# A DeepFM-with-CIN kernel: three fields by look-up, weight moves on two DMA queues, field terms folded into an existing product chunk

**Profiler page.** One profiled execution on the slowest core, in us unless ns is written; L12 is line 12 of the kernel. 1 busy time (PEld: TensorE's weight loads), 2 busy tenths in 40 slices (PEclk: granted clock), 3 DMA queues, 4 the chain that ended last, 5 costly groups with the idle time before them and its releaser, 6 DMA issues.

```text
span 603.6 us, 6880 instructions
## 1 busy us (share of the span) xinstructions
PE 496.2 (82%) x2476; PEld 417.6 (69%) x2476; DVE 335.2 (56%) x545; ACT 317.6 (53%) x642; POOL 373.5 (62%) x393
## 2 busy tenths in 40 slices
PE   0982002019999999999999999999999999999898
PEld 0980001016788888888888888888788888888786
DVE  6710002510385858576766758585857676675636
ACT  0010005401476758576666667676757576666763
POOL 6777777877777777777777777777777760000000
PEclk9996555555899999999999999999999999999989
DMA  8922222221222222222222222222222220000000
GB/s 263 206 19 39 34 33 33 26 11 8 8 7 8 8 8 8 9 7 8 8 7 8 8 9 9 7 8 8 8 8 8 8 7 0 2 0 2 0 1 2
DMA packets 21651, 12.94 MB, mean 21 GB/s; under 512 B 12844, under 2 KB 20721, under 8 KB 21361
## 3 DMA queue, kind: packets, MB, share of 16 engines
q0 software_dynamic: 12416, 3.40, 16.6%
q1 hardware_dynamic: 7789, 5.48, 3.6%
q10 hardware_dynamic: 1412, 3.61, 1.6%
HBM read 12.28 MB, written 0.19 MB: 21 GB/s over the span
## 4 chain that ended last, share of the span: by engine, by line
PE 77%; SPq 11%; DMA 5%; ACT 3%; DVE 2%; issue 1%; DVEq 0%
SPq L360 10%; PE ps_q L883 8%; PE ps_q L884 7%; PE ps_q L885 7%; PE ps_s L866 7%; PE ps_mlp L920 4%; PE ps_mlp L922 4%; PE ps_y L961 4%; PE ps_y L962 4%; PE ps_t L890 2%; PE ps_t L891 2%; PE ps_t L892 2%; PE ps_y L907 2%; PE ps_s L856 2%; DMA w<-cin_w 2%; PE ps_q L878 2%
## 5 line engine op out<-in xcount | busy, mean ns | idle before, releaser
L408 POOL DMA_INDIRECT emb<-rows,row_ix x388 | 373.2, 962 | 120.5 <-issue 117.9
L640 DVE TENSOR_TENSOR z_lo<-ps_s,z_hi 126x512 fp32r<-126x512 f32 (+2 forms) x192 | 132.4, 690 | 80.5 <-ACT ps_s L471 79.0
L466 ACT ACTIVATE z_hi<-ps_s 127x512 fp32r<-127x512 f32 (+2 forms) x192 | 114.3, 595 | 86.7 <-PE ps_s L866 86.5
L471 ACT ACTIVATE ps_s<-ps_s 127x512 f32<-127x512 f32 (+2 forms) x192 | 115.3, 600 | 0.0
L883 PE MATMUL ps_q<-z_lo,zw_hi 126*127 126x512 f32 (+2 forms) x192 | 85.4, 445 | 3.5 <-DVE z_lo L640 3.5
L866 PE MATMUL ps_s<-xt,pick 128*128 128x512 f32 (+1 forms) x192 | 75.9, 409 | 3.1 <-DVE xt L632 3.1
L884 PE MATMUL ps_q<-z_hi,zw_lo 126*127 126x512 f32 (+2 forms) x192 | 76.8, 400 | 0.0
L885 PE MATMUL ps_q<-z_hi,zw_hi 126*127 126x512 f32 (+2 forms) x192 | 76.4, 398 | 0.0
L632 DVE TENSOR_TENSOR xt<-ps_s,xt 52x512 fp32r<-52x512 f32 x32 | 21.9, 684 | 71.0 <-ACT xt L459 70.6
L856 PE MATMUL ps_s<-tables,by_pos 128*52 128x128 f32 x128 | 19.7, 282 | 48.1 <-ACT by_pos L451 48.1
L856 PEld LDWEIGHTS ps_s<-tables,by_pos 128*52 128x52 f32 x128 | 13.8, 108 | 52.3 <-issue 48.4
(11 more groups left out here) (163 smaller groups left out, 862.5 us busy)
## 6 DMA issues: line engine op xcount, KB each, us to landing
emb<-rows,row_ix POOLq DMA_INDIRECT x388, 3.0
w_space<-cin_w SPq DMA_DIRECT2D x1, 1664.0 KB, 12.2
w<-cin_w ACTq DMA_DIRECT2D x1, 1664.0 KB, 12.3
w_space<-rows ACTq DMA_DIRECT2D x2, 826.5 KB
m_raw<-mlp_w SPq DMA_DIRECT2D x2, 650.0 KB
m_raw<-mlp_w SPq DMA_DIRECT2D x1, 625.0 KB
tables<-weight_tables SPq DMA_DIRECT2D x1, 524.5 KB, 18.5
w<-y_scratch SPq DMA_DIRECT2D x26, 2.5 KB
```

The costliest lines, as they stand in the source:

```text
L408: pool.indirect_dma_start(emb[t % EMB][:, f, :], None, rows, bass.IndirectOffsetOnAxis(row_ix[:, t, f:f + 1], 0)).then_inc(gathered[t], 16)
L466: act.activation(z_hi[0:k, c, :], ps[0:k, :], ACT.Square)
L471: act.activation(ps[0:k, :], ps[0:k, :], ACT.Square).then_inc(hi_ready, 1)
L640: dve.tensor_tensor(z_lo[0:k, u % NC, :], ps_s[s_no(t, u) % RING][0:k, :], z_hi[0:k, u % NC, :].bitcast(F32), ALU.subtract).then_inc(lo_re ...
```

**Old kernel.**

| what | value |
|---|---|
| time, median of 3 runs | 606.95 us (605.67 to 607.83) |
| the profiled execution | 605.48 us, its span 603.6 us |
| TensorE busy / ScalarE / VectorE / GpSimd | 82% / 53% / 56% / 62% of the span |
| TensorE idle while the weight moves run | 48.1 us, to 97.2 us |
| first weight move issued, sums of the moved parts begin | 59.2 us, 131.1 us |
| first matmul of the tile loop | 153.97 us |
| first matmul of the first tile's fourth chunk | about 162.4 us |
| one tile in the steady loop | about 28.1 us |
| last indirect gather | before 0.825 of the span |

**Computes.**

```python
emb = embed_table[f_ix, x_idx]                      # n x 26 x 16
lin1 = w1_table[f_ix, x_idx].sum(axis=1, keepdims=True) + w1_bias
s = emb.sum(axis=1)
fm = 0.5 * ((s * s).sum(-1) - (emb * emb).sum(axis=(1, 2)))[:, None]
h = emb.reshape(n, F * D)
h = jax.nn.relu(h @ mlp_w1 + mlp_b1)
h = jax.nn.relu(h @ mlp_w2 + mlp_b2)
mlp_out = h @ mlp_w3 + mlp_b3
x0 = emb.transpose(0, 2, 1)
last = x0
for W in (cin_w0, cin_w1, cin_w2):
    last = jnp.einsum('ndl,ndf,klf->ndk', last, x0, W)
    feats.append(last)
cin_out = jnp.concatenate(feats, axis=-1).sum(axis=1)
return lin1 + fm + mlp_out + cin_out @ lin_w + lin_b
```

**Patch.**

- Three fields instead of two are looked up from the third tile on; the third table lies in the space of the first MLP weights. The matmuls of the look-ups move to other chunks, and the third row is picked at the start of the next tile. The ring of gathered tiles goes from six to four.
- The CIN weights are loaded in halves on two queues. The weight moves go out on SyncE's and ScalarE's queues, each after the store that it reads, and the sums follow group by group. The look-up tables are loaded on SyncE's queue behind the moves (before: ScalarE's queue, ahead of them), and ScalarE takes their high parts just before the loop.
- The fields become 26 rows of the third chunk (copied by one more ScalarE instruction a quad), so that the two field matmuls a quad go away.
- The last tile is joined to the one ahead like the other tiles.

```diff
--- before.py
+++ after.py
...
@@ -28,7 +28,7 @@
-LOOKS = 2
+LOOKS = 3
...
@@ -114,8 +113,8 @@
...
-    CK = [NW, P, NX_ - P]
-    PICKS = [P, P, NX_ - P]
+    LIN = 96
+    CK = [P, P, LIN + F]
...
@@ -142,17 +142,16 @@
...
-        row_ix = sb("row_ix", [P, T, F], I32)
-        EMB = 6
+        row_ix = idx_raw
+        EMB = 4
...
@@ -186,9 +187,11 @@
...
-        w1_space = sb("w1_space", [P, LOOKS * LW])
+        w1_space = sb("w1_space", [P, 2 * LW])
         w1 = w1_space[:, 0:K * F].rearrange("p (k f) -> p k f", f=F)
-        look_raw = [w1_space[:, i * LW:(i + 1) * LW] for i in range(LOOKS)]
+        m1_raw = sb("m1_raw", [P, C8, H])
+        m1_space = m1_raw[:].rearrange("p c h -> p (c h)")
+        look_raw = [w1_space[:, 0:LW], w1_space[:, LW:2 * LW], m1_space[:, 0:LW]]
...
@@ -313,18 +319,33 @@
...
-        KEYS = {3: 0, 7: 1}
-        ROWS = {5: 0, 9: 1}
-        PICKED = {7: 0, 11: 1}
+        KEYS = {1: 0, 5: 1, 9: 2}
+        ROWS = {3: 0, 7: 1, 11: 2}
+        PICKED = {5: 0, 9: 1}
         def joined(t):
-            return 0 < t < T - 1
...
-        MOVES = N1 + N1 + N2 + N1 + N3 + N2 + 6 + 2
+            return 0 < t < T
+        CONSTS = 15
+        MOVES = [N1 + N1 + N1 + 2, N2 + N2 + 2, N3 + 2]
...
+        def move(eng, g, col, n_b, n_d, n_c, src, offset, st_a, st_c, st_b):
+            for a in range(GROUPS[g]):
+                eng.dma_start(moved[a * n_c:(a + 1) * n_c, g, col:col + n_b * n_d].rearrange("c (b d) -> c b d", d=n_d),
+                              bass.AP(src.tensor, src.offset + offset + a * st_a, [[st_c, n_c], [st_b, n_b], [1, n_d]])
+                              ).then_inc(moved_in[g], 16)
+        def move_lin(eng, g, col, n, row, offset, st_a):
+            n_a = GROUPS[g]
+            eng.dma_start(moved[0:n_a * n_a, g, LINO + col:LINO + col + n],
+                          bass.AP(yl_dram.tensor, yl_dram.offset + row * 2 * NX_ + offset,
+                                  [[st_a, n_a], [2 * NX_, n_a], [1, n]])).then_inc(moved_in[g], 16)
...
@@ -332,7 +353,8 @@
...
-            sp.dma_start(w1[:], cin_w1).then_inc(w1_in, 16)
+            sp.dma_start(w2[0:HALF_P], cin_w2[0:HALF_P]).then_inc(w2_in, 16)
+            sp.dma_start(w1[0:HALF_P], cin_w1[0:HALF_P]).then_inc(w1_in, 16)
...
@@ -344,52 +366,34 @@
...
-            sp.wait_ge(y_copied, 4)
-            sp.dma_start(y12_dram, y12[:]).then_inc(y_stored, 16)
-            sp.dma_start(y13_dram, y13[:]).then_inc(y_stored, 16)
-            sp.dma_start(y23_dram, y23[:]).then_inc(y_stored, 16)
-            sp.dma_start(yl_dram, yl[:]).then_inc(y_stored, 16)
+            for n, (dram, here) in enumerate(((y12_dram, y12), (y13_dram, y13), (y23_dram, y23), (yl_dram, yl))):
+                sp.wait_ge(y_copied, n + 1)
+                sp.dma_start(dram, here[:]).then_inc(y_stored[n], 16)
             sp.wait_ge(moved_zeroed, 1)
-            sp.wait_ge(y_stored, 16 * 4)
...
             W = NX_
...
+            move(sp, 0, WO[1], N2, N2, N1, y12_dram, 0, N2 * W, N2, W)
+            move(sp, 0, XO + X12 + X13, N2, N3, N1, y12_dram, X12, N2 * W, N3, W)
+            sp.wait_ge(y_stored[3], 16)
+            move_lin(sp, 0, F2, N2, 0, 0, N2)
+            move_lin(sp, 0, F3, N3, 0, X12, N3)
+            move(sp, 1, XO + X12, N1, N3, N2, y12_dram, X12 + X13, W, N3, N2 * W)
...
+            sp.wait_ge(look_zeroed, 1)
+            for i in range(LOOKS):
+                if i == 2:
+                    sp.wait_ge(look_zeroed, 2)
+                at = (F - LOOKS + i) * V
+                sp.dma_start(look_raw[i][0:P - 1, :], rows[at:at + (P - 1) * COLS, :].rearrange(
+                    "(p c) r -> p (c r)", c=COLS)).then_inc(look_in[i], 16)
+                sp.dma_start(look_raw[i][P - 1:P, 0:LAST * R], rows[at + (P - 1) * COLS:at + V, :].rearrange(
+                    "(p c) r -> p (c r)", c=LAST)).then_inc(look_in[i], 16)
...
@@ -429,7 +433,8 @@
...
-            act.dma_start(w2[:], cin_w2).then_inc(w2_in, 16)
+            act.dma_start(w2[HALF_P:P], cin_w2[HALF_P:P]).then_inc(w2_in, 16)
+            act.dma_start(w1[HALF_P:P], cin_w1[HALF_P:P]).then_inc(w1_in, 16)
...
@@ -461,9 +466,11 @@
             def square(t, u):
                 q, c = divmod(u, NC)
-                ps, k = ps_s[s_no(t, u) % RING], (NROW, CK[1], CK[2])[c]
+                ps, k = ps_s[s_no(t, u) % RING], (P, P, LIN)[c]
                 act.wait_ge(filled, s_no(t, u) + 1)
                 act.activation(z_hi[0:k, c, :], ps[0:k, :], ACT.Square)
+                if c == 2:
+                    act.activation(z_hi[LIN:LIN + F, c, :], ps[LIN:LIN + F, :], ACT.Copy)
                 if c == 0:
                     if NQ * t + q >= 2:
                         act.wait_ge(prod_ready, NQ * t + q - 1)
...
@@ -512,46 +519,54 @@
...
+            act.wait_ge(y_blocks, 2)
...
-            act.wait_ge(look_zeroed, 1)
...
-            start_tile(0)
+            act.activation(t_own[:], ps_y[0:X12, BANK - N3:BANK], ACT.Copy).then_inc(t_copied, 1)
+            copy_by_position(0)
+            act.wait_ge(moved_zeroed, 1)
+            act.wait_ge(y_stored[1], 16)
+            W = X13 + X23
+            move(act, 0, WO[2], N3, N3, N1, y13_dram, 0, N3 * W, N3, W)
+            act.wait_ge(y_stored[2], 16)
+            move(act, 1, WO[2], N3, N3, N2, y23_dram, 0, N3 * X23, N3, X23)
+            act.wait_ge(y_stored[3], 16)
+            move_lin(act, 1, 0, N1, F2, NX_, N1)
+            move_lin(act, 1, F3, N3, F2, X12 + X13, N3)
+            move(act, 2, XO, N1, N2, N3, y13_dram, X13, W, N2, N3 * W)
+            move_lin(act, 2, 0, N1, F3, NX_ + X12, N1)
+            move_lin(act, 2, F2, N2, F3, NX_ + X12 + X13, N2)
+            x_high(0, 0)
+            x_high(0, 1)
...
+            for u in range(NC):
+                square(0, u)
             act.wait_ge(za_done, 1)
...
+            for i in range(LOOKS):
+                act.wait_ge(look_in[i], 32)
+                act.activation(look_hi[i][:], look_raw[i][:], ACT.Copy).then_inc(look_hi_ready, 1)
             for t in range(T):
                 tile(t)
                 if t + 1 < T:
...
@@ -711,6 +724,8 @@
                 z_low(t, 1)
                 if joined(t):
                     hidden2(t - 1)
+                if looks(t - 1 + LEAD):
+                    pick_row(t - 1 + LEAD, 2)
                 z_low(t, 2)
             def keys_to_one_hot(t, i):
...
@@ -739,46 +754,53 @@
...
-            start_tile(0)
+            dve.wait_ge(s_blocks, 1)
+            for g, ps in enumerate((ps_q[0], ps_q[1], ps_t)):
+                dve.wait_ge(moved_in[g], 16 * MOVES[g])
+                dve.tensor_tensor(total[0:ORD[g], g, :], ps[0:ORD[g], 0:NCOL], moved[0:ORD[g], g, :],
+                                  ALU.add).then_inc(total_ready, 1)
...
+            dve.wait_ge(m1_lo_ready, 1)
+            dve.memset(look_raw[2][96:P, LAST * R:LW], 0.0).then_inc(look_zeroed, 1)
...
+            for u in range(NC):
+                z_low(0, u)
...
             for i in range(LOOKS):
                 dve.wait_ge(look_hi_ready, i + 1)
                 dve.tensor_tensor(look_lo[i][:], look_raw[i][:], look_hi[i][:].bitcast(F32),
                                   ALU.subtract).then_inc(look_lo_ready, 1)
...
             for t in range(T):
                 tile(t)
                 if t + 1 < T:
...
@@ -874,13 +896,10 @@
                 if c == 0:
                     if g >= 2:
                         pe.wait_ge(q_bank_free, g - 1)
-                    x = xt[t % 2]
-                    pe.matmul(ps, zl_hi[:, e, 0:NROW], x[:, 4 * h:4 * h + 4, :], start=True, stop=False)
-                    pe.matmul(ps, zl_lo[:, e, 0:NROW], x[:, 4 * h:4 * h + 4, :], start=False, stop=False)
                 pe.wait_ge(lo_ready, s_no(t, u) + 1)
                 hi_x, lo_x = z_hi[0:k, c, :], z_lo[0:k, c, :]
                 hi_w, lo_w = zw_hi[0:k, c, 0:NROW], zw_lo[0:k, c, 0:NROW]
-                pe.matmul(ps, hi_w, lo_x, start=False, stop=False)
+                pe.matmul(ps, hi_w, lo_x, start=(c == 0), stop=False)
                 pe.matmul(ps, lo_w, hi_x, start=False, stop=False)
                 mm = pe.matmul(ps, hi_w, hi_x, start=False, stop=(c == NC - 1))
                 if c == 1:
...
@@ -964,42 +983,40 @@
...
+            for g in range(3):
+                pe.wait_ge(total_ready, g + 1)
+                for n, col, k in (blocks[0], blocks[3], blocks[2], blocks[1], blocks[5], blocks[4]):
+                    mm = pe.matmul(by_row_ps(n)[0:k, 0:NW], total[0:ORD[g], g, col:col + k], to_sq[0:ORD[g], g, 0:NW],
+                                   start=False, stop=(g == 2 and n in (1, 4)))
+            mm.then_inc(by_row_done, 1)
             pe.wait_ge(pick_in, 16)
-            pe.wait_ge(y_copied, 4)
             for u in range(NC):
                 picked(0, u)
-            pe.wait_ge(total_ready, 3)
...
-            pe.matmul(ps_q[0][0:F, 0:NW], ident[0:F, 0:F], by_row[0:F, 3, 0:NW], start=True, stop=False)
```

(160 more changed lines are left out.)

38 lines of the change are left out of this document (10 added, 28 removed).

**Estimate beforehand.** TensorE was taken to pace the tile loop, and the pair-weight moves to set the end of the front. 607 - 8.1 + 12 - 5 + 6 = 611.9 us; forecast 612 us, range 594 to 626.

**Outcome.** Slower: a run takes 2.5% more time than it did.

The changed kernel takes 622.23 us (median of 9 runs, 619.84 to 623.54) against 607.5 us for the kernel before (10 runs, 605.09 to 608.38): a ratio of 1.0249, 95% interval 1.023 to 1.0267, so 2.5% slower.

What follows compares the result with a forecast made beforehand.

Steps and rivals of the forecast that it cites:

- The front: Ahead of the loop: shorter moves' gain nearly all given back by three tables ending near 162 us; +6 us.
- strongest way to the other side: Tables land by 135 us, sharing no DMA engines, and look-ups add no waiting: about 570 us; faster overall given 0.29.
- The moves: Pair-weight moves ahead of the loop shrink from 72 us to about 25, alone starting the loop some 40 us earlier.
- The loop: Tile loop, paced by TensorE: net -8.1 us of matmuls, then +12 us of more waiting.
- removed field matmuls: Tile loop: two field matmuls a quad go, 0.23 us each, 128 of them, saving 29.4 us.
- third look-up in full: Tile loop: eight more matmuls, 1.52 us up to the next matmul, 14 times, costing 21.3 us.
- new waits: Tile loop: uncovered wait for squares, extra ScalarE copy, later product sums; 0.8 us more a tile, +12 us.
- product sums to wait for the third picked row: At a tile's start, behind VectorE's other work; part of the 0.8 us more waiting a tile, not sized alone.
- The join: Last tile: joining saves the 3.1 us hand-over and about 2 us at the slow clock behind it; -5 us.

**Why the forecast had the sign right and the size wrong.**

**Outcome and main cause.** The kernel became 2.5% slower (622.23 against 607.5 us) because the tile loop, ready to start 74 us earlier, had to stop for 79.31 us in its first tile until the third look-up table was in. That is shown, not argued: the same kernel with nothing but its table loads split into 112 and 15 partitions took 539.42 us, 83 us less, without that stop and with the same period per tile. The stop gives the whole gain back; the largest part of what is lost beyond it lies in the loop, 11.7 us in 13 tiles.

**The front: right, and slightly short.** The forecast said that three tables of 34 us each, queued behind the moves, would give back the whole gain and put the first tile's fourth chunk 6 us later. They landed 33.5 and 32.2 us apart, and the chunk came 5.9 us later. That the loads went out near 60 us, as the forecast said, was in part luck: its own 25 us of moves, which read blocks that the kernel before stored from 45.85 us on, would have ended at 71 us or later; the moves took 13.8 us and the first load went out at 61.03. What was missed is the 3.5 us behind the chunk. After the stop the granted clock is at the lower of its two levels (1.2 GHz; 0.52 of full speed over the stop), and matmuls of 512 columns follow each other every 0.42 us instead of 0.23 until about 173 us. In the kernel with split loads, which has the same look-ups and no stop, that stretch takes 26.22 us instead of 28.76; so the restart costs 2.5 us, and the changed loop the other 1.0.

**Why a table takes 33 us.** 826.5 KB in 32 to 33 us is some 26 GB/s, and 112 + 15 partitions take under 11 us where 127 take 33. The load is slow by itself: from 145 to 163 us no engine works and no gather runs, and the 16 DMA engines together are busy 0.06 of the time, which is the share of one. The view of that stretch in the changed kernel (stretch and its length, us; busy time of five engines; then granted clock, DMA share, GB/s):

```profile
145.00:163.00 18.00, 0.00 (x0) 0.00 (x0) 0.00 (x0) 0.00 (x0) 0.00 (x0) 0.50 0.06 26
```

The Trainium skill ("DMA: Bandwidth & Descriptors", "Why a DMA increments its semaphore by 16 and not by 1") states that a transfer runs on the largest number of DMA engines, up to 16, that divides the slowest dimension of both its source and its destination, and gives 127 partitions as a case of one engine. The share of 0.06 and the two runs with split loads agree with that rule. It wasn't used in the forecast, which took the 34 us from the trace; by it the 34 us were a matter of shape. The forecast's strongest way to the other side had the tables landing early because nothing would share their DMA engines; the third load still took 32 us with only gathers beside it, and with nothing at all from 145 us on.

**The moves: shorter than forecast, for the most part by one of its two reasons.** The forecast took the moves from 72 us to about 25, and the loop's start some 40 us earlier, because half went to another queue and no table load ran beside them. They took 13.8 us, and the loop was ready 74 us earlier. The second reason does most of it: the kernel before with only its table loads split needs 19.3 us for its 53 moves on one queue, where it had needed 64.0 (25.5 instead of 70.2 us with the smaller ones), and takes 559.23 us. Two queues, with the moves sent out after each store, bring the 25.5 to 13.8 us. Against that kernel the change with split loads gains another 20 us (539.42): its loop starts 27 us earlier and runs longer.

**The loop: the step that failed.** The forecast credited the removed field matmuls in full (29.4 us, 1.84 us a tile), charged the third look-up in full (21.3 us, 1.52 us a tile), and set 0.8 us a tile, 12 us, for new waits: +3.9 us in all, or +0.48 us in a tile with three look-ups. Measured is +0.91 us a tile (29.07 against 28.16), 11.7 us in 13 tiles; for that the new waits in its sum would have to be 1.23 us a tile instead of 0.8. Over the whole kernel the loop's share is an estimated 12.9 us (the 17.5 us between the profiled executions, less 5.9 for the front and 2.5 for the restart, plus the 3.8 that the join gave back), against the 3.9. The parts, by single alterations: with two look-ups the changed loop, whose fields are rows of the third chunk, takes 28.39 us a tile, 0.23 us longer than before, though 1.84 us of matmuls are gone; the third look-up adds 0.68 us, though its matmuls are 1.66 us (1.52 and 0.14 for its keys). So the credit was worth nothing and the charge less than half:

- The removed matmuls needed only the fields, not the squares, so TensorE ran them while ScalarE and VectorE prepared the chunk. Without them it reaches the same wait sooner: the loss at a tile's second chunk went from 0.41 to 0.86 us, the 0.45 us that two matmuls had taken there, and it stays at 0.84 when ScalarE's copy is left out.
- The copy of 26 rows adds 0.6 us of ScalarE to each quad. It delays the last chunk of a tile and, behind it on VectorE, the inputs of the next. With two look-ups TensorE loses 1.17 us there; without the copy 0.45, and a tile takes 27.71 us. So of the 2.1 us that ate the saving, 0.68 us are the copy. The other 1.4 us remain without it; that TensorE arrives earlier at results that come no earlier is shown for the 0.45 us at the second chunk, and is the reading that fits for the rest.
- The third look-up's matmuls run in the place of that wait: TensorE loses 0.34 us there instead of 1.17, which is most of the difference between 1.66 us of work and 0.68 us of time.
- The forecast also expected the product sums to wait for the third picked row. That is small: their last group starts 1.20 us behind the pick matmul ahead of it, 1.04 before.

**The join: right, a little smaller.** The forecast was -5 us: 3.1 of waiting at the hand-over to the last tile and 2 at the slow clock behind it. With the join alone undone the last step took 29.66 us instead of 25.82, so the join is worth 3.8 us. The end behind that step is 20.8 us with it and without, so the 1.2 us by which the end shrank against the kernel before are not the join's.

**Still open.** What the third look-up is for in this kernel shows only when the front is short: with two look-ups, no copy and split loads the gathers (24 a tile, one each 1.25 us) held the last five tiles at about 30 us. The changed loop with two look-ups, its copy kept, and split loads was not run, so whether the gathers would bind there is an inference. Nor was the ring of four tiles instead of six, or the place of the look-ups, altered alone; what they do to the period is inside the 0.23 and 0.68 us.

**What to carry to other kernels.**

Before a transfer is moved to another place in the program, ask how long it takes by itself and whether its shape lets it spread over the DMA engines: here splitting 127 partitions into 112 and 15 was worth 83 us in one kernel and 49 us in the other (607.9 to 559.23), more than all that was rearranged around it (20 us). Work that waits for nothing is cheap while it stands in front of a wait: here taking out two matmuls of 0.45 us made the wait longer by as much, so price a removed instruction by what its engine does next, not by its duration. And a stage that gets faster is worth only as much as the latest input of the stage behind it is early: write down when that input lands first.

**What the runs showed of the hardware.**

- A load of 127 partitions x 6,664 bytes runs at 26 GB/s while nothing else moves, with the 16 DMA engines busy 0.06 of the time together, one engine's share; split into 112 and 15 partitions, it lands in under 11 us instead of 32 to 33.
- Such a load on ScalarE's queue made small moves on SyncE's queue three times as slow (1.2 against 0.36 us each), although the core moved only some 33 GB/s in all at that time. Both rates are measured with nothing else changed. That moves and load meet on one DMA engine is the reading that fits, since the load keeps no more than one busy; no view shows on which engine a move ran.
- The stop costs more than itself: behind 79 us without a matmul, those from 168.1 to about 173 us followed each other every 0.42 us instead of 0.23 (the lower level of the granted clock), which cost 2.5 us.
